# Expanding the convolution kernels: the scaling moves from VectorE to ScalarE

### What does this kernel compute?

```python
G = np.array([[1 / 4, 0, 0], [-1 / 6, -1 / 6, -1 / 6], [-1 / 6, 1 / 6, -1 / 6],
              [1 / 24, 1 / 12, 1 / 6], [1 / 24, -1 / 12, 1 / 6], [0, 0, 1]])
...
xt = jnp.einsum('ti,nchwij,uj->nchwtu', BTj, tiles, BTj)
wt = jnp.einsum('ti,ocij,uj->octu', Gj, weight, Gj)
wt = wt * (1.0 - mask)
...
yt = jnp.einsum('goctu,ngchwtu->ngohwtu', wtg, xtg)
```

### Which lines change?

On each of the four stages, ScalarE now scales the middle input twice ("parts"), scales the two sums that VectorE made, and writes the two end points. VectorE makes two sums and then four outputs by adding or subtracting a part. The two engines hand over by semaphores per stage: VectorE no longer waits after each of its operations. ScalarE scales the masks of a block after both of that block's stages.

```diff
--- before.py
+++ after.py
@@ -2063,18 +2063,30 @@
 
 def kernel_points_phase(nc, name, w, points):
 
+
+
     with Phase(nc, name) as ph:
         sb, sem = ph.sb, ph.sem
         k9 = sb("k9", [P, KB, KERNEL, KERNEL, C])
         half = sb("half", [P, TILE_IN, KERNEL, C])
         mask = sb("mask", [P, TILE_IN, TILE_IN, C])
-        s0, s1 = sb("s0", [P, TILE_IN, C]), sb("s1", [P, TILE_IN, C])
+        sums, parts = sb("sums", [P, 2, TILE_IN, C]), sb("parts", [P, 2, TILE_IN, C])
         one = sb("one", [P, 1])
-        loaded, mask_in, step, masked = sem("loaded"), [sem(f"mask_in{k}") for k in range(TILE_IN)], sem("step"), sem("masked")
+        loaded, mask_in, masked = sem("loaded"), [sem(f"mask_in{k}") for k in range(TILE_IN)], sem("masked")
         one_s, kept = sem("one"), sem("kept")
+        summed, ends_s, parts_s, scaled, made = (sem(n) for n in ("summed", "ends", "parts", "scaled", "made"))
         mask_d = w["mask"].rearrange("(k p) t u o -> p k t u o", p=P)
         k_d = w["weight"].rearrange("(k p) i j o -> p k (i j o)", p=P)
         chunks = [(kb, t) for kb in range(KB) for t in range(TILE_IN)]
+
+        def stage(q):
+            kb = q // 2
+            if q % 2 == 0:
+                return tuple(k9[:, kb, i] for i in range(KERNEL)), KERNEL
+            return tuple(half[:, :, j] for j in range(KERNEL)), TILE_IN
+
+        def out_of(q, k):
+            return half[:, k] if q % 2 == 0 else points[:, q // 2, k]
 
         with nc.Block() as block:
             @block.sync
@@ -2092,43 +2104,67 @@
 
             @block.scalar
             def _(act):
+                def scale_inputs(q):
+                    (w0, w1, w2), n = stage(q)
+                    if q:
+                        act.wait_ge(made, 4 * q)
+                        act.wait_ge(ends_s, 2 * q)
+                    act.activation(parts[:, 0, 0:n], w1, ACT.Copy, scale=-1.0 / 6).then_inc(parts_s, 1)
+                    act.activation(parts[:, 1, 0:n], w1, ACT.Copy, scale=1.0 / 12).then_inc(parts_s, 1)
+
+                def scale_sums(q):
+                    (w0, w1, w2), n = stage(q)
+                    for k, f in enumerate((-1.0 / 6, 1.0 / 6)):
+                        act.wait_ge(summed, 2 * q + k + 1)
+                        act.activation(sums[:, k, 0:n], sums[:, k, 0:n], ACT.Copy, scale=f).then_inc(scaled, 1)
+
+                def ends_of(q):
+                    (w0, w1, w2), n = stage(q)
+                    act.activation(out_of(q, 0), w0, ACT.Copy, scale=0.25).then_inc(ends_s, 1)
+                    act.copy(out_of(q, 5), w2).then_inc(ends_s, 1)
+
+                def keep(kb):
+                    for t in range(TILE_IN):
+                        act.wait_ge(mask_in[t], 16 * kb + 16)
+                        act.activation(mask[:, t], mask[:, t], ACT.Identity, scale=-1.0, bias=one[:]).then_inc(kept, 1)
+
                 act.wait_ge(one_s, 1)
-                for kb, t in chunks:
-                    act.wait_ge(mask_in[t], 16 * kb + 16)
-                    act.activation(mask[:, t], mask[:, t], ACT.Identity, scale=-1.0, bias=one[:]).then_inc(kept, 1)
+                act.wait_ge(loaded, 16 * KB)
+                for kb in range(KB):
+                    for q in (2 * kb, 2 * kb + 1):
+                        scale_inputs(q)
+                        scale_sums(q)
+                        ends_of(q)
+                    keep(kb)
 
             @block.vector
             def _(dve):
-                done = [0]
-
-                def then(ins):
-
-                    ins.then_inc(step, 1)
-                    done[0] += 1
-                    dve.wait_ge(step, done[0])
-
-                def expand(w0, w1, w2, out, n):
-
-                    a, b = s0[:, 0:n], s1[:, 0:n]
-                    then(dve.tensor_scalar(out(0), w0, 0.25, None, ALU.mult))
-                    then(dve.tensor_copy(out(5), w2))
-                    then(dve.tensor_tensor(a, w0, w2, ALU.add))
-                    for k, op in ((1, ALU.add), (2, ALU.subtract)):
-                        then(dve.tensor_tensor(b, a, w1, op))
-                        then(dve.tensor_scalar(out(k), b, -1.0 / 6, None, ALU.mult))
-                    then(dve.scalar_tensor_tensor(out=a, in0=w0, scalar=0.25, in1=w2, op0=ALU.mult, op1=ALU.add))
-                    for k, f in ((3, 0.5), (4, -0.5)):
-                        then(dve.scalar_tensor_tensor(out=b, in0=w1, scalar=f, in1=a, op0=ALU.mult, op1=ALU.add))
-                        then(dve.tensor_scalar(out(k), b, 1.0 / 6, None, ALU.mult))
-
-                dve.wait_ge(loaded, 16 * KB)
-                for kb in range(KB):
-                    expand(k9[:, kb, 0], k9[:, kb, 1], k9[:, kb, 2], lambda t: half[:, t], KERNEL)
-                    expand(half[:, :, 0], half[:, :, 1], half[:, :, 2], lambda u: points[:, kb, u], TILE_IN)
+                def expand(q):
+                    (w0, w1, w2), n = stage(q)
+                    if q:
+                        dve.wait_ge(made, 4 * q)
+                        dve.wait_ge(ends_s, 2 * q)
+                    dve.tensor_tensor(sums[:, 0, 0:n], w0, w2, ALU.add).then_inc(summed, 1)
+                    dve.scalar_tensor_tensor(out=sums[:, 1, 0:n], in0=w0, scalar=0.25, in1=w2, op0=ALU.mult, op1=ALU.add).then_inc(summed, 1)
+                    for k in range(2):
+                        dve.wait_ge(parts_s, 2 * q + k + 1)
+                        dve.wait_ge(scaled, 2 * q + k + 1)
+                        dve.tensor_tensor(out_of(q, 2 * k + 1), sums[:, k, 0:n], parts[:, k, 0:n], ALU.add).then_inc(made, 1)
+                        dve.tensor_tensor(out_of(q, 2 * k + 2), sums[:, k, 0:n], parts[:, k, 0:n], ALU.subtract).then_inc(made, 1)
+
+                def apply_mask(kb):
+                    dve.wait_ge(made, 8 * (kb + 1))
+                    dve.wait_ge(ends_s, 4 * (kb + 1))
                     for t in range(TILE_IN):
                         n = kb * TILE_IN + t
                         dve.wait_ge(kept, n + 1)
                         dve.tensor_tensor(points[:, kb, :, t], points[:, kb, :, t], mask[:, t], ALU.mult).then_inc(masked, 1)
+
+                dve.wait_ge(loaded, 16 * KB)
+                for kb in range(KB):
+                    expand(2 * kb)
+                    expand(2 * kb + 1)
+                    apply_mask(kb)
                 dve.wait_ge(masked, KB * TILE_IN)
```

### What does the profiler show before the change?

One profiled execution on the slowest core, in us unless ns is written; L12 is line 12 of the kernel. 1 busy time (PEld: TensorE's weight loads), 2 busy tenths in 40 slices (PEclk: granted clock), 3 DMA queues, 4 the chain that ended last, 5 costly groups with the idle time before them and its releaser, 6 DMA issues. The chain is left out here.

```text
span 6053.9 us, 62938 instructions
## 1 busy us (share of the span) xinstructions
PE 4724.3 (78%) x18620; PEld 2892.3 (48%) x18620; DVE 4448.6 (73%) x7105; ACT 2636.4 (44%) x4207; POOL 3469.5 (57%) x2221
## 2 busy tenths in 40 slices
PE   5788888888888888707997799917746299959997
PEld 2233333333333333405665688804533176748886
DVE  5988888888888887767887434466876888863444
ACT  5566666666666664504443222213324144422321
POOL 4888888888888887007884244420000388722444
PEclk7788888888888888858998899958877699979998
DMA  1011111111111110440010234442127000102444
GB/s 54 35 43 39 39 42 39 39 39 39 42 39 42 42 42 28 160 47 5 5 5 10 58 108 128 121 153 71 50 94 151 3 5 5 5 26 73 129 128 135
DMA packets 225608, 350.19 MB, mean 58 GB/s; under 512 B 80640, under 2 KB 130816, under 8 KB 222992
## 3 DMA queue, kind: packets, MB, share of 16 engines
q1 hardware_dynamic: 168976, 235.25, 13.1%
q0 software_dynamic: 56320, 111.36, 7.6%
HBM read 254.22 MB, written 92.27 MB: 57 GB/s over the span
## 5 line engine op out<-in xcount | busy, mean ns | idle before, releaser
L676 DVE TENSOR_TENSOR_SCAN mamba_hb<-mamba_dA,mamba_state,mamba_bank 128x512 f32<-128x512 f32 x1024 | 1255.3, 1268 | 71.3 <-ACT mamba_dA L560 16.5
L1492 PE MATMUL g_edges_near_sum<-g_edges_rhs,g_edges_lo 128*128 128x320 f32 x2816 | 845.2, 452 | 277.0 <-ACT g_edges_lo L1347 217.3
L1492 PEld LDWEIGHTS g_edges_near_sum<-g_edges_rhs,g_edges_lo 128*128 128x128 f32 x2816 | 538.9, 198 | 481.8 <-ACT g_edges_lo L1347 218.3
L258 POOL TENSOR_TENSOR mamba_hc_hi<-mamba_hb,mamba_c_ring 128x1024 f32<-128x1024 f32 x256 | 603.1, 2356 | 253.9 <-DVE mamba_hb L676 253.9
L672 DVE TENSOR_TENSOR mamba_bank<-mamba_dtu,mamba_bank 128x1024 f32<-128x1024 f32 x512 | 628.3, 1227 | 102.5 <-POOL mamba_hc_hi L258 31.0
L560 ACT ACTIVATE mamba_dA<-mamba_dt,mamba_a_neg 128x512 f32<-128x512 f32 x1024 | 654.8, 711 | 4.1 <-POOL mamba_dt L238 3.0
L376 PE MATMUL mamba_bank<-mamba_hc_lo,mamba_ident 128*128 128x512 f32 x1024 | 588.0, 703 | 59.2 <-POOL mamba_hc_lo L254 59.2
L1669 POOL DMA_INDIRECT g_experts_xg<-g_rows,g_experts_ids x304 | 307.7, 1012 | 562.6 <-PE g_experts_bank L1726 437.6
L262 POOL TENSOR_TENSOR mamba_y_hi<-mamba_y_hi,mamba_hc_hi 128x1024 f32<-128x1024 f32 x256 | 601.7, 2350 | 20.2
L254 POOL TENSOR_TENSOR mamba_hc_lo<-mamba_hb,mamba_c_ring 128x1024 f32<-128x1024 f32 x256 | 601.8, 2351 | 4.0 <-DVE mamba_hb L676 4.0
L1313 POOL DMA_INDIRECT g_edges_rows_g<-g_table,g_edges_ends x352 | 416.3, 1183 | 269.9 <-DVE g_edges_lo_i L1438 163.2
(11 more groups left out here) (375 smaller groups left out, 7912.4 us busy)
## 6 DMA issues: line engine op xcount, KB each, us to landing
mamba_c_ring<-mamba_c_rows SPq DMA_DIRECT2D x128, 512.0 KB, 3.7
g_slots<-g_experts_yo SPq DMA_DIRECT2D x152, 256.0 KB, 2.1
g_features_xt<-x SPq DMA_DIRECT2D x32, 512.0 KB, 5.1
g_features_ends<-in_L_ffn_edge_index SPq DMA_DIRECT2D x32, 512.0 KB, 4.0
g_rows<-g_features_by_token POOLq DMA_DIRECT2D x32, 512.0 KB, 5.8
g_experts_xt<-x SPq DMA_DIRECT2D x32, 512.0 KB, 5.1
kernels_mask<-in_L_conv_mask SPq DMA_DIRECT2D x12, 768.0 KB, 8.1
mamba_xt<-in_x SPq DMA_DIRECT2D x16, 512.0 KB, 3.8
```

What stands on the lines that cost most here:

```text
L258: pool.tensor_tensor(hc_hi[:], hb[:, n % 2, HM:MB], c, ALU.mult).then_inc(hhi_s, 1)
L676: dve.tensor_tensor_scan(out=hb[:, n % 2, m], data0=dA[:, n % 2, m], data1=bank[:, DBU + m % 2], initial=state[:, b, n, m:m + 1], op0=ALU. ...
L1492: mm = pe.matmul(near_sum[:, j, 0:NHI * TW], lo[:, q % BUFS, j * P:(j + 1) * P], rhs[:, q % BUFS].rearrange("p n c -> p (n c)"), start=Fal ...
```

### What were the times without the change?

| | value |
|---|---|
| median of 3 runs | 6053.28 us (6047.56 to 6058.13) |
| the profiled execution: its own time / its span | 6055.47 / 6053.9 us |
| busy share: PE, VectorE (DVE), ScalarE (ACT), GpSimd (POOL) | 78%, 73%, 44%, 57% |
| granted TensorE clock, mean | 0.868 of full speed |

### What did the forecast say?

VectorE's unbroken 72.6 us between two barriers was taken to bound the phase; stages and multiplies summed to 56.1 us, 57.3 with hand-overs, about 15 us saved. Forecast 6038 us, 6031 to 6045 eight times in ten.

### What happened to the run time?

The edit hardly moved the run time (-0.31%).

| | before | after |
|---|---|---|
| median | 6055.62 us (10 runs) | 6035.68 us (10 runs) |
| profiled execution: own time / span | 6055.47 / 6053.9 us | 6036.4 / 6034.7 us |
| VectorE in the phase, first operation to end of the last mask multiply | 72.6 us | 54.0 us |

The ratio is 0.9969, with a 95% interval of 0.9959 to 0.9978: 19.9 us less by the medians, 13 to 25 by the interval.

A forecast was written before the change was run, and what follows sets the result against it.

The forecast's parts named there:

- VectorE has no break: Kernel-expanding phase between two barriers: VectorE works 72.6 us unbroken, so its savings end the phase earlier by as much.
- ScalarE's third pass: Each stage: VectorE makes two sums, then waits for this first scaled sum; first small stage 6.6 us, large stages 11.8 each.
- the second small stage: Second small expansion stage: ScalarE has made its parts while VectorE still masks, so the stage takes 5.7 us.
- the mask scaling stays ahead of the multiplies: ScalarE's mask scaling, 1.575 us a pass, stays ahead of VectorE's mask multiplies, 10.10 us for six.
- the second block's masks have been loaded by then: Before the second multiplies: masks scaled some 19 us after the first multiply began before; new stages take about as long.
- The forecast's sum for the stretch: VectorE's phase: 6.6 + 5.7 + 2 x 11.8 + 2 x 10.1 = 56.1 us, 57.3 with hand-overs.
- A ScalarE pass: ScalarE's passes in the expansion stages: 1.575 us at 128x1536, about 0.93 us at 768 by interpolation.
- VectorE's operations without waits: VectorE's two-tensor adds in the stages: 0.958 us each at 128x768 and 1.758 us at 128x1536.
- hand-overs between the engines: Between VectorE and ScalarE in the phase: an allowance of 1.2 us added to the sum.
- The way to slower: Expansion phase: engines do not overlap, stages pay both sets of passes, mask scaling exposed; 101.7 us, kernel 6082; slower: 0.03.

### Why was the prediction right?

The prediction was 6038 us, in 6031 to 6045, with about 15 us saved; the kernel took 6035.68 us, 19.9 us less than before, with an interval of 13 to 25 us. That it came so near is in part luck: the forecast started from 6053.28 us, the median of the first three runs, where ten gave 6055.62, and it put the saving some 5 us too low; the two errors partly cancel.

The main cause is that 24 scalings and copies left VectorE. In this phase, between two barriers, VectorE's chain is the whole time from the landing of the weights to the end of the last multiply, 72.6 us before, and ScalarE was busy for only 18.9 us of it. With every scaling put back on VectorE, the new order and the absence of waits kept, the stretch from VectorE's first operation to the end of its last mask multiply went from 54.0 to 67.1 us: 13.1 us of the 18.6 saved there. The other 5.5 us are the waits after each operation, with the new order; the trace of that run gives nearly all of them to the waits, since its 12 operations a stage start some 0.12 us sooner after one another than before. With the scalings on ScalarE and only the waits put back the stretch was 55.7 us:

| VectorE's stretch, us | waits after each operation | no such waits |
|---|---|---|
| scalings on VectorE | 72.6 (before) | 67.1 |
| scalings on ScalarE | 55.7 | 54.0 (after) |

The two parts do not simply add: the waits cost 5.5 us over 48 operations, and 1.8 us over 24 of which some wait for ScalarE anyway.

- That VectorE has no break, so that what it saves ends the phase earlier: right. The stretch became 18.6 us shorter, and the next phase's first transfer was issued 55.8 us after the first operation instead of 74.4.
- That VectorE starts a stage's outputs when ScalarE's third pass, the first scaled sum, is done: right. With the end points put ahead of the scaled sums, so that the awaited pass stood fifth, the stretch grew from 54.0 to 60.9 us.
- That in the second small stage ScalarE's parts (the twice scaled middle input) are made under the mask multiplies: right. They were done by 4032.3 us, the multiplies at about 4034.9, and the four outputs began without idle time.
- That the mask scaling stays ahead of the multiplies, and that the second block's masks have been loaded by then: right. Each block's six scalings ran in 8.90 us without a gap and began 2.9 us ahead of the multiplies.
- The forecast's sum for the stretch, 57.3 us against 54.0 measured, was mis-sized in three terms, all on the same side. A ScalarE pass was put at 0.93 and 1.575 us; the new ones last 0.83 and 1.47 us and start 0.75 and 1.38 us apart. VectorE's operations without waits start 0.87 and 1.67 us apart, not 0.958 and 1.758. And 1.2 us were allowed for hand-overs between the engines: by starts and durations they took about 0.1 us behind the awaited pass and 0.04 us at the end of a stage, some 0.6 us in all.
- The way to slower, that the engines would not overlap and the kernel would take 6082 us: it did not happen. Adds beside a busy ScalarE took 0.955 and 1.754 us, against 0.958 and 1.758 before.

The pass that was mis-sized is told of in the Trainium skill, "ScalarE: Activation LUTs", section "What ACT_TABLE_LOAD costs": a pass with constant scale and bias takes 186 ns + 0.833 ns a column, and a scale or bias that is a one-column tile adds some 93 ns. The trace agrees: an estimate from that is 0.826 and 1.466 us, and the scalings took 0.826 to 0.834 and 1.467 to 1.482 us. The forecast had taken its rate from the mask passes, whose bias is such a tile (1.575 us at 128x1536), and from an exponential whose scale is such a tile (0.711 us at 128x512).

### What carries over to other kernels?

Where a barrier closes a phase and one engine fills it, count that engine's operations, and move the ones with one source to an engine that idles; that was worth 13 to 17 us of 72.6 here, and dropping the waits 2 to 5.5. Put the passes that the full engine waits for first in the helper's order, and the results that nobody waits for last: the wrong order cost 7 us. Work for the next stage whose inputs are ready belongs under the full engine's present work.

### What did the runs show that was not expected?

A wait after each VectorE operation, even where it asks only for the operation just issued, has a price: neighbours start 0.99 us apart with it and 0.87 without at 128x768, so some 0.12 us each. In the trace of the kernel before, with the waits:

```profile
4006.99 0.56 DVE L2114 COPY kernels_half<-kernels_k 128x768 f32<-128x768 f32 x1
4007.59 0.96 DVE L2115 TENSOR_TENSOR kernels_s<-kernels_k 128x768 f32<-128x768 f32 x1
4008.58 0.96 DVE L2117 TENSOR_TENSOR kernels_s<-kernels_s,kernels_k 128x768 f32<-128x768 f32 x1
...
4015.92 0.96 DVE L2113 TENSOR_SCALAR points<-kernels_half 128x1536 f32<-128x1536 f32 x1
```

A copy takes part in it: 0.60 us to the next start here, 0.47 with all scalings on VectorE and no such waits. The Trainium skill, "VectorE: DVE Perf Modes", section "The DRAIN you can't avoid", says of a chain of eight copies that the semaphore costs nothing extra; in this case's traces it does cost, and the measurement decides.

A single time scatters by half of the whole effect: in five profiled executions VectorE began this phase between 3997.4 and 4007.6 us, after the same code. With the waits put back, the one time was the lowest of all, 6025.56 us, though the stretch was 1.8 us longer than with the change. The stretch ranks such variants; in all three experiments it came out within half a microsecond of what was expected.
